# Four graph layers on one core: the order of TensorE's float32r products, and one GpSimd scaling for four graphs

## The edit

TensorE's step is put in another order: `l3_product` now stands behind `l0_project`, and all float32 products follow one another around the turn of the step; most lags are one larger. `adjacency` now waits for the scaled matrices of the whole group. `scale_edges` is one tensor_tensor over four graphs, with the inverse degrees broadcast, in place of four tensor_scalar operations. The idle products (`keep_warm`, 11 and 7 of them) at the start are gone. The steps of ScalarE, VectorE and GpSimd are in another order, and `fill` and `drain` of all four engines are written anew to fit (left out here except for their first lines).

```diff
--- before.py
+++ after.py
@@ -458,7 +458,7 @@

             def adjacency(g, ahead=-7):
                 i, j = g // GROUP % 2, g % GROUP
-                made(pe, s_rhs_ready, g)
+                group_made(pe, s_rhs_ready, g)
                 group_made(pe, w_col_ready, g)
                 bank_free(g, adj_kept, e_att_ready, ahead)
                 pe.matmul(bank_adj[:, 0:P + 2], h_t[:, i, j], s_rhs[:, i, j],
@@ -558,173 +558,183 @@
                               [chunk(ax3_lo[:, r], c) for c in range(KT)], wl3_hi, wl3_lo, l3_done)

             def step(s):
-                stage(l3_aggregate, s, 7)
+                stage(conv2_aggregate, s, 5)
+                stage(l3_aggregate, s, 8)
+                stage(l2_aggregate, s, 6)
+                stage(l3_sources, s, 7)
+                stage(conv1_product, s, 4)
+                stage(conv2_product, s, 5)
+                stage(l2_product, s, 6)
+                stage(l0_project, s, 2)
+                stage(l3_product, s, 8)
+                stage(conv1_aggregate, s, 3)
                 stage(adjacency, s, 0)
                 stage(l0_aggregate, s, 2)
-                stage(conv2_aggregate, s, 4)
-                stage(l3_product, s, 7)
-                stage(l2_aggregate, s, 5)
-                stage(l3_sources, s, 6)
-                stage(conv1_product, s, 3)
-                stage(conv2_product, s, 4)
-                stage(l2_product, s, 5)
-                stage(l0_project, s, 1)
-                stage(conv1_aggregate, s, 2)
             def fill():
-                keep_warm(11)
                 l0_project(0)
-                keep_warm(7)
...
-            for s in range(11, 63):
+            for s in range(13, 64):
                 step(s)
             drain()
...
@@ -870,25 +880,25 @@
                                bias=shift_std[:, r:r + 1]).then_inc(out_ready, 1)

             def step(s):
+                stage(keep_adj, s, 1)
+                stage(norm_l3, s, 11)
+                stage(round_sh, s, 5)
                 stage(round_ax3, s, 8)
-                stage(scale_x3, s, 8)
-                stage(keep_adj, s, 1)
-                stage(shift_l3, s, 10)
-                stage_group(edge_weights, s, -2)
-                stage(round_sh, s, 5)
-                stage(variance, s, 9, "l3")
-                stage(exp_elu, s, 8)
                 stage(round_ax, s, 6)
                 stage(leaky, s, 7)
                 stage(variance, s, 3, "l0")
-                stage(norm_l3, s, 10)
+                stage(scale_x3, s, 7)
                 stage(exp_att, s, 7)
+                stage(variance, s, 9, "l3")
                 stage(relu_u, s, 4)
+                stage(shift_l3, s, 10)
                 stage(variance, s, 4, "l1a")
                 stage(variance, s, 5, "l1b")
                 stage(keep_pb, s, 2)
+                stage(exp_elu, s, 8)
+                stage(round_z, s, 3)
+                stage_group(edge_weights, s, -1)
                 stage(round_xt, s, 0)
-                stage(round_z, s, 3)
             def fill():
...
-            for s in range(12, 64):
+            for s in range(13, 64):
                 step(s)
             drain()
...
@@ -1509,396 +1537,424 @@
                     .then_inc(y_ready["l3"], 1)

             def step(s):
+                stage(src_weight, s, 4)
                 stage(base_sum, s, 2)
+                stage(split_z, s, 1)
+                stage(l0_residual, s, 0)
+                stage(elu_sum, s, 6)
+                stage_group(degrees, s, -5)
+                stage(means, s, 0, "l0")
+                stage(split_sh, s, 2)
+                stage(l3_residual, s, 6)
                 stage(split_ax3, s, 5)
-                stage(src_weight, s, 4)
-                stage_group(masks, s, 1)
-                stage_group(degree_inverse, s, -4)
-                stage(split_z, s, 1)
+                stage(masked, s, 4)
+                stage(split_ax, s, 3)
+                stage(means, s, 6, "l3")
+                stage(conv1_bias, s, 1)
                 stage_pair(node_inverse, s, -1)
-                stage(means, s, 6, "l3")
-                stage(l0_residual, s, 0)
-                stage_group(degrees, s, -6)
-                stage(split_sh, s, 2)
+                stage(att_inv, s, 4)
+                stage(l2_bias, s, 3)
+                stage_group(edge_inverse, s, -3)
+                stage(attention, s, 4)
+                stage_group(raw_degree_inverse, s, 0)
                 stage_pair(node_clamp, s, -2)
-                stage_group(count_edges, s, -4)
-                stage(elu_sum, s, 5)
-                stage(means, s, 0, "l0")
-                stage_pair(node_rowsum, s, 0)
-                stage_group(degree_ratio, s, 1)
-                stage(split_ax, s, 3)
-                stage(masked, s, 4)
-                stage_group(edge_inverse, s, -3)
-                stage_group(edge_clamp, s, -4)
-                stage_group(raw_degree_inverse, s, 0)
-                stage(conv1_bias, s, 1)
-                stage_pair(node_scale, s, -1)
-                stage(l2_bias, s, 3)
-                stage(beta_bias, s, 1)
-                stage(att_inv, s, 4)
-                stage_group(degree_clamp, s, -6)
+                stage_group(degree_clamp, s, -5)
                 stage(means, s, 1, "l1a")
                 stage(l1_residual, s, 2)
-                stage(attention, s, 4)
+                stage_pair(node_scale, s, -1)
+                stage_group(incidence, s, -5)
+                stage_group(degree_inverse, s, -4)
                 stage(means, s, 2, "l1b")
-                stage_group(incidence, s, -5)
                 stage(l2_residual, s, 3)
-                stage(l3_residual, s, 5)
+                stage_group(masks, s, -1)
+                stage_pair(node_rowsum, s, 0)
+                stage_group(count_edges, s, -4)
                 stage(stats_of, s, 3, "l2")
+                stage_group(edge_clamp, s, -4)
+                stage(beta_bias, s, 1)
+                stage(moments, s, 3, "l2")
+                stage_group(degree_ratio, s, 1)
                 stage(dst_weight, s, 3)
-                stage(moments, s, 3, "l2")
             def fill():
...
-            for s in range(9, 61):
+            for s in range(10, 61):
                 step(s)
             drain()
...
@@ -1974,10 +2030,11 @@
                                    ALU.mult).then_inc(an_ready, 1)

             def scale_edges(g):
-                i, j = g // GROUP % 2, g % GROUP
+                i = g // GROUP % 2
                 group_made(pool, edges_inverted, g)
-                pool.tensor_scalar(s_rhs[:, i, j, 0:P], h_t[:, i, j], edge_inv[:, i, j:j + 1], None,
-                                   ALU.mult).then_inc(s_rhs_ready, 1)
+                pool.tensor_tensor(s_rhs[:, i, :, 0:P], h_t[:, i],
+                                   edge_inv[:, i].unsqueeze(2).to_broadcast([P, GROUP, P]),
+                                   ALU.mult).then_inc(s_rhs_ready, GROUP)

             def split_xt(g):
                 r = g % 2
@@ -1987,149 +2044,153 @@
                                    xt_hi[:, r].bitcast(F32), ALU.subtract).then_inc(xt_split, 1)

             def step(s):
-                stage(scale_l1b, s, 6)
-                stage(power, s, 7, "l2")
-                stage(scale_scores, s, 7)
+                stage(scale_scores, s, 6)
+                stage(split_xt, s, 0)
+                stage(power, s, 9, "l3")
+                stage(power, s, 2, "l0")
                 stage_from_group2(scale_adjacency, s, 0)
-                stage(split_xt, s, 2)
-                stage(scale_edges, s, 0)
-                stage(power, s, 3, "l0")
-                stage(scale_l0, s, 3)
-                stage(power, s, 9, "l3")
-                stage(power, s, 4, "l1a")
-                stage(scale_l1a, s, 4)
-                stage(power, s, 5, "l1b")
-                stage(add_eps, s, 6, "l2")
+                stage(scale_l0, s, 2)
+                stage_group(scale_edges, s, -1)
+                stage(power, s, 3, "l1a")
+                stage(scale_l1a, s, 3)
+                stage(power, s, 4, "l1b")
+                stage(add_eps, s, 5, "l2")
+                stage(scale_l1b, s, 4)
+                stage(power, s, 5, "l2")
             def fill():
...
-            for s in range(12, 64):
+            for s in range(12, 63):
                 step(s)
             drain()

```

More of the change, by code:

```diff
@@ L715, in drain @@
                 l2_product(62)
+                l3_product(60)
                 l3_aggregate(61)
@@ L988, in fill @@
-                variance(1, "l3")
-                exp_att(2)
+                variance(4, "l1b")
+                shift_l3(1)
+                keep_adj(9)
+                round_sh(5)
+                round_ax3(2)
+                norm_l3(0)
+                norm_l3(1)
+                variance(7, "l0")
+                scale_x3(3)
+                relu_u(6)
+                exp_elu(2)
+                leaky(3)
+                round_ax(4)
```

(113 more changed lines are left out.)

871 lines of the change are left out of this document (412 added, 459 removed).

## The program it belongs to

```python
# H = (adj != 0); w = first row of adj; deg = adj.sum(-1)
# L0: agg = adj @ x / max(deg, EPS);  relu(concat([x, agg], 2) @ W.T)
# L1: Dn = 1/(H @ w); Be = 1/H.sum(1)
#     conv(x, W, b) = Dn * (H @ (Be * (H.T @ (x @ W.T)))) + b
#     y = conv(layer_norm(relu(conv(x, W1, b1)), gamma, beta), W2, b2) + x
# L2: (adj @ (x @ W + b)) / deg
# L3: Wh = x @ W; e = leaky_relu(Wh @ a1 + (Wh @ a2).T)
#     attention = softmax(where(adj > 0.5, e, NEG_INF), axis=1)
#     elu(attention @ Wh)
x = _layernorm(x + _L0_gnn_ref(x, adj, L0_gnn_W), axis=-1)
x = _layernorm(x + _L1_gnn_ref(x, adj, ...), axis=-1)
x = _layernorm(x + _L2_gnn_ref(x, adj, ...), axis=-1)
x = _layernorm(x + _L3_gnn_ref(x, adj, ...), axis=-1)
```

## Where the time went without the edit

| | before |
|---|---|
| kernel time, median of 3 runs | 602.29 us (600.68 to 602.35) |
| the profiled execution's own time, and its span | 600.75 us, 599.0 us |
| TensorE busy over the span | 575.1 us (96%) |
| VectorE busy | 557.5 us (93%) |
| ScalarE busy | 489.2 us (82%) |
| GpSimd busy | 469.7 us (78%) |
| TensorE busy from 560 to 580 us, and its granted clock | 17.33 of 20.00 us, 1.00 |
| TensorE busy from 580 to 599 us, and its granted clock | 9.06 of 19.00 us, 0.59 |
| chain of waits, TensorE's share | 77% |

### Profiler output for the unedited kernel

One profiled execution on the slowest core, in us unless ns is written; L12 is line 12 of the kernel. 1 busy time (PEld: TensorE's weight loads), 2 busy tenths in 40 slices (PEclk: granted clock), 3 DMA queues, 4 the chain that ended last, 5 costly groups with the idle time before them and its releaser, 6 DMA issues.

```text
span 599.0 us, 16601 instructions
## 1 busy us (share of the span) xinstructions
PE 575.1 (96%) x3964; PEld 524.0 (87%) x3964; DVE 557.5 (93%) x2321; ACT 489.2 (82%) x1563; POOL 469.7 (78%) x828
## 2 busy tenths in 40 slices
PE   7789999999999999999999999999999999999983
PEld 6578888999999999999999999999999999998872
DVE  4999899999999999999999999999999999999983
ACT  3656878888888888888888888888888888889774
POOL 3459758888898888888888888888888888887641
PEclk9999999999999999999999999999999999999985
DMA  8612111231203122120312213121311311000010
GB/s 307 242 71 55 41 50 37 73 89 71 91 1 124 38 72 90 72 90 11 115 36 79 83 72 89 41 86 37 115 47 72 90 69 57 36 3 36 2 45 26
DMA packets 18814, 42.83 MB, mean 72 GB/s; under 512 B 4000, under 2 KB 5152, under 8 KB 18720
## 3 DMA queue, kind: packets, MB, share of 16 engines
q1 hardware_dynamic: 18432, 41.46, 20.5%
q10 hardware_dynamic: 288, 0.33, 0.3%
HBM read 33.36 MB, written 8.42 MB: 70 GB/s over the span
## 4 chain that ended last, share of the span: by engine, by line
PE 77%; POOL 8%; issue 7%; DVE 5%; ACT 2%; DMA 1%; DVEq 0%; POOLq 0%; SPq 0%; ACTq 0%
PE bank_l L471 8%; PE bank_l L472 8%; PE bank_l L474 8%; PE bank_conv L471 8%; PE bank_conv L472 8%; PE bank_conv L474 8%; PE bank_sh L494 8%; PE bank_agg L494 8%; PE bank_l L494 4%; PE bank_l L489 4%; PE bank_adj L464 2%; POOL rstd_l L1931 2%; PE bank_adj L545 1%; POOL rstd_l1a L1931 1%; POOL an_l1b L1936 1%
## 5 line engine op out<-in xcount | busy, mean ns | idle before, releaser
L1931 POOL TENSOR_TENSOR rstd_l<-var_eps_l,minus_half 128x1 f32<-128x1 f32 x192 | 116.0, 604 | 34.8 <-ACT squares_l L853 33.9
L853 ACT ACTIVATE squares_l<-y,shift_l 128x256 f32<-128x256 f32 x128 | 64.8, 506 | 18.8 <-DVE shift_l L1150 17.9
L471 PE MATMUL bank_l<-wl_hi,ax_hi 128*128 128x256 f32 x256 | 72.1, 305 | 2.0 <-DVE ax_lo L1436 1.6
L494 PEld LDWEIGHTS bank_sh<-s_l1a,h 128*128 128x128 f32 x512 | 66.4, 191 | 7.4 <-POOL s_l1a L1936 4.4
L494 PE MATMUL bank_sh<-s_l1a,h 128*128 128x128 f32 x512 | 68.0, 276 | 3.0 <-POOL s_l1a L1936 3.0
L1931 POOL TENSOR_TENSOR rstd_l1a<-var_eps_l1a,minus_half 128x1 f32<-128x1 f32 x64 | 41.9, 655 | 32.7 <-ACT squares_l1a L853 29.8
L472 PE MATMUL bank_l<-wl_lo,ax_hi 128*128 128x256 f32 x256 | 66.5, 283 | 0.0
L471 PE MATMUL bank_conv<-w_hi,sh_hi 128*128 128x256 f32 x256 | 62.9, 282 | 0.0
L472 PE MATMUL bank_conv<-w_lo,sh_hi 128*128 128x256 f32 x256 | 61.6, 277 | 0.0
L805 ACT ACTIVATE sh_hi<-bank_sh 128x512 fp32r<-128x512 f32 x64 | 38.3, 598 | 26.7 <-PE bank_sh L494 26.6
L1936 POOL TENSOR_SCALAR s_l<-adj_sb,rstd_l 128x128 f32<-128x128 f32 x64 | 55.3, 864 | 5.7
(11 more groups left out here) (142 smaller groups left out, 2129.2 us busy)
## 6 DMA issues: line engine op xcount, KB each, us to landing
xt_in<-in_x_feats SPq DMA_DIRECT2D x15, 512.0 KB, 3.7
x_in<-in_x_nodes SPq DMA_DIRECT2D x15, 512.0 KB, 4.7
out_x<-out_st SPq DMA_DIRECT2D x15, 512.0 KB, 4.8
a_in<-in_adj_rows SPq DMA_DIRECT2D x16, 256.0 KB, 2.7
at_in<-in_adj_cols SPq DMA_DIRECT2D x16, 256.0 KB, 3.0
deg_row<-degrees_dram SPq DMA_DIRECT2D x14, 256.0 KB, 3.9
w<-in_w_t SPq DMA_DIRECT2D x1, 512.0 KB, 5.8
w_g<-in_w_t SPq DMA_DIRECT2D x1, 512.0 KB, 7.6
```

The lines of the kernel that those rows point to most:

```text
L471: pe.matmul(psum, hi[c], w_hi[:, c], start=(c == 0), stop=False)
L494: mm = pe.matmul(chunk(psum, c), chunk(stationary, c), moving, start=True, stop=True)
L853: act.activation(squares[n][:, r], Y[n][:, r], ACT.Square, scale=WIDTH[n] ** -0.5, bias=shift[n][:, r:r + 1], accum_out=var_eps[n][:, r:r ...
L1931: pool.tensor_tensor(rstd[n][:, r:r + 1], var_eps[n][:, r:r + 1], minus_half[:], ALU.pow).then_inc(rstd_ready[n], 1)
```

## Measured

The kernel now needs 0.51% more time.

The changed kernel takes 604.45 us (median of 5 runs, 604.0 to 605.18) against 600.9 us for the kernel before (median of 5 runs, 600.09 to 602.35). The ratio is 1.0051, with a 95% interval of 1.0033 to 1.0069: slower by half a per cent. The profiled execution took 604.05 us, with a span of 602.2 us against 599.0 us.

A forecast was written before the change was run, and what follows sets the result against it. The prediction took TensorE to bound the loop, with VectorE limiting the gain. From 602.3 us, 5 us off for regrouping and 1 us given back, the start cancelling and the ends counted as none: 598.3 us, range 593.0 to 603.5 us.

The forecast's parts named there:

- TensorE sets the pace, so only a shorter list of its own shortens the loop: TensorE mid-run: busy 100.00 of 100.00 us, one step every 8.68 us, so only shortening its list shortens the loop.
- Each entry of TensorE into float32r holds it for 0.08 us more, and one entry of two goes, worth 5 us: TensorE's step: first float32r product behind float32 takes 0.20 us, the next 0.12; some 60 steps save 0.08 us each, 5 us.
- VectorE is the limit, give back 1 us: VectorE in the loop: busy 96.53 of 100 us, 8.38 us a step against TensorE's new 8.60; 1 us given back.
- The merged scaling is off the path: GpSimd's single scaling: between 0.62 and 2.47 us, off the path; time freed only keeps the scaled matrices on time.
- Idle products and cold clock cancel: At the start: idle products before the degree rows go, 1.72 us; first real products run at 1.2 GHz, costing 2 us.
- The redrawn ends count nothing: Fill and drain: the redrawn ends may bring or cost some 2 us; none counted.
- The way to the other side: Slower by over 0.3%, chance 0.18: clock low through much of first 20 us, VectorE takes most gain; about 606 us.

## Looking back

### Why the prediction was wrong

The forecast was 598.3 us, 4 us faster than the 602.3 us it started from; measured were 604.45 us against 600.9 us, slower by 3.5 us. The gain that it counted on, 5 us from grouping TensorE's float32r products, does not exist. The main cause of the loss is GpSimd: seven small operations in a row, which end in the scaled scores that TensorE transposes once a step, took 0.3 us longer in a step, because more of them started while VectorE was reading two tensors from SBUF. That cost 1.84 us in the loop, of 3.2 us in all. Point by point:

- **"TensorE sets the pace, so only a shorter list of its own shortens the loop."** Half right. TensorE is busy 99.9 to 100 of 100 us in the middle in both kernels, but that share includes waits of 0.1 us, since matmuls overlap and each is counted to its end. A second chain closed the loop: the second layer's first product `conv1_product`, `u` made of it by VectorE, the relu and squares on ScalarE, then GpSimd's seven operations, and the transpose just ahead of the next `conv1_product`. In the kernel before it was 0.22 us late in one step of four and had some 0.4 us to spare in the others. A busy share of GpSimd of 86% hid this.
- **"Each entry of TensorE into float32r holds it for 0.08 us more, and one entry of two goes, worth 5 us."** This is the step that failed. The 0.20 us between the first float32r product and the next is real, but the float32 products ahead of it end 0.08 us sooner: eight of them cost 0.81 us with a float32r product behind them and 0.89 us with a float32 one. Both together cost 1.60 us before and 1.59 us after. The gain was nothing, and the whole forecast of "faster" stood on it. With a second entry put back, on a kernel that hardly waited, the same products cost 2.31 us in the steps without a new wait, as they do without that entry.
- **"VectorE is the limit, give back 1 us."** The wrong engine. With 0.24 us of VectorE's work a step taken out, in `elu_sum` (an operation of the last layer that reads PSUM), the loop stayed at 398.6 us (398.3 us after, 396.5 us before).
- **What the prediction did not have: GpSimd beside VectorE.** The sum had no term for it. A GpSimd operation that starts while VectorE reads two tensors from SBUF ends a fixed time behind that VectorE operation. The new orders of the two engines moved such meetings from `s_l`, GpSimd's scaling of the adjacency matrix by the first norm (0.90 us in the mean before, 0.61 us after), to four operations of the list that ends in the scores: they grew by 0.10, 0.07, 0.12 and 0.12 us, 0.40 us in all, and the scores started 0.31 us later behind the transpose of the step. TensorE's waits for them grew by 0.17 us in four steps, and the loop by 1.84 us. VectorE's `base_sum` (128x256, two tensors from SBUF) has part in this. With it cut to 8 of 256 columns the list lost 0.18 us, the kernel took 600.4 us and the loop shrank by 2.5 us. With `elu_sum` cut by as much the list lost nothing, the kernel took 602.9 us and the loop did not shrink. With one operation taken out of GpSimd's list alone (the addition of epsilon to the variance of the third layer's norm, 0.32 us) the kernel took 599.8 us and the loop shrank by 3.2 us. The other 0.22 us of the list's growth stand beside VectorE's score products and `bias_row`; no run took these away, and none put the old orders back.
- **"The merged scaling is off the path."** Right as far as the runs show. With four scalings put back alone the kernel took 605.75 us, 1.0087 of the kernel before against 1.0051, with intervals that overlap.
- **"Idle products and cold clock cancel."** Right in the sum, by the time of the kernel: with the idle products put back alone it took 604.33 us against 604.45 us. Its terms were off. The idle products in front of the degree rows held TensorE for 1.56 us, not 1.72 us. From the first real product to the first aggregation, TensorE took 6.48 us without idle products and 5.18 us with them before, so that the slow pace cost 6.48 - (5.18 - 1.56) = 2.9 us in the profile of the changed kernel; in that of the run with `elu_sum` cut it was 5.82 us, and the cost 2.2 us.
- **"The redrawn ends count nothing."** Wrong by about 1.4 us of the 3.2 us of span. Graph 10 comes 1.72 us later, and the end gives 0.36 us back. Which place in the fill is to blame stays open. Two that the trace shows are not enough for it: a clock of 0.91 from 20 to 40 us, and a wait of TensorE of 1.0 to 1.1 us at 53 to 55 us, are there too in the runs with the idle products back and with `elu_sum` cut, which reach graph 10 at 136.86 and 136.73 us, as the kernel before does at 136.75 us. No run changed the order of the fill alone.

The way to the other side that the prediction named (a low clock through the fill, and VectorE taking the gain) was in the main not what happened, though its time, about 606 us, was nearer: the slow pace at the start was real but cost 2 to 3 us and not 5, and VectorE had no gain to take.

### What to carry to other kernels

When matmuls overlap in the trace, price a change of order by the sum from the start of one run of products to the start of the run after the next, and not by the distance between two starts at the seam: what one product gains there its neighbour may lose. A pace-setting engine with no visible idle time can still be held by a loop through three others, so follow the inputs of its first product of a step back for one period, and see how late the last of them comes. And when the order of VectorE or GpSimd is redrawn, look at which GpSimd operations now start while VectorE reads two tensors from SBUF: such meetings cost only where somebody waits. Here they moved from `s_l` to a list that TensorE waits for.

### What the runs showed of the hardware that was not expected

A GpSimd operation that starts while VectorE reads two tensors from SBUF ends a fixed time behind that VectorE operation: 0.05 us for an addition of 128x1 (0.19 us alone), 0.43 us for a power of 128x1 (0.57 us alone), 0.48 us for a scaling of 128x128 (0.60 us alone), each within 0.01 us in the changed kernel. So an operation on one column can take 0.40 us, twice its time, and its length depends on how much of the VectorE operation was left: with the addition of epsilon taken out, the same 128x128 scaling started elsewhere and took 0.64 and 0.70 us. Where the GpSimd operation starts first, VectorE can be the one that takes longer: in that run `base`, 0.47 us otherwise, took 0.58 us when it started 0.08 to 0.15 us behind the scaling.

The same run of products has more than one duration at the same clock. Timeline of TensorE after, the first of `conv2_product` and the row behind its last, which marks its end, in two steps that follow one another:

```profile
304.49 0.28 PE L471 MATMUL bank_conv<-w_hi,sh_hi 128*128 128x256 f32 x1
...
305.86 0.28 PE L471 MATMUL bank_l<-wl_hi,ax_hi 128*128 128x256 f32 x1
...
313.02 0.28 PE L471 MATMUL bank_conv<-w_hi,sh_hi 128*128 128x256 f32 x1
...
314.44 0.28 PE L471 MATMUL bank_l<-wl_hi,ax_hi 128*128 128x256 f32 x1
```

The same twelve products take 1.37 us in the first and 1.42 us in the second, at a granted clock of 1.00 in both. The transpose had waited in the first step and not in the second, but that is not the reason: in the kernel before, most steps without a wait take 1.37 us, and without the addition of epsilon steps without a wait take 1.37 and 1.41 us in turn. The cause stays open. In the mean of a loop it is little, 1.37 us before, 1.38 us after and 1.39 us without the addition of epsilon, but it bears on the sums: in that run the waits fell by 0.34 us in four steps and the four steps by 0.28 us.
